# Attention scores on row tiles, one maximum per group of heads, slots normalised by ScalarE, and the first attention image laid beside the last token experts

## The chip, the cores and the metric

The kernel runs on the 8 cores of one Trainium2 chip, each core taking 8 of the 64 images. The metric is the device time of the slowest core, in microseconds (us). The engines are named as in the profile: PE (TensorE matmuls), PEld (its weight loads), DVE (VectorE), ACT (ScalarE), POOL (GpSimd) and SP (which issues transfers).

## The reference

Each image is 196 tokens of width 192. The model is four blocks with residuals:

```
h = tok(x)                                   # patches times a matrix
h = h + TTT_attention(layernorm(h))          # one gradient step per head, 12 heads of 16
h = h + experts_of_4(layernorm(h))           # argmax router, gelu MLP
h = h + attention(layernorm(h))              # the block that is changed
h = h + soft_moe(layernorm(h))               # 1024 slots, 64 experts of 16 slots
```

The third block rotates q and k (rope), takes `q @ k.T / 4` for 12 heads, masks causally, prepends a sink logit to the softmax, multiplies the weights with v and projects. The fourth block takes logits of tokens against 1024 slot vectors, one softmax over the tokens (dispatch, which makes the slots, each then layer-normalised) and one over the slots (combine, which mixes the experts' outputs back).

## The kernel before

The work of a core runs in three stages, each in a fixed order written out for every engine; engines wait for each other by semaphores, and a wait holds up everything behind it on its engine.

**Token stage** (0 to some 258 us): the first two blocks and the token experts, software-pipelined over images. `hidden(n, e)` and `output(n, e)` are the two matmuls of expert e, `gelu` on ACT lies between, `add_expert` on DVE takes the result.

**Attention and dispatch stage** (to 570 us): `body(m, n, f)` runs attention of image m beside the dispatch of image n = m - 1 and the input projection of image f = m + 1. Attention works in 4 groups of 3 heads. For group g, `scores` writes 3 PSUM banks, `peaks` (DVE) takes a negated maximum for each of two row tiles of each head and a minimum with the sink, `weights_exp` (ACT) takes 6 exponentials, `turn_scores` (PE) transposes 9 blocks, `weightsT_out` (ACT) copies them, `values` (PE) multiplies with v. q is stored as `qT[96, group, head, tokens]` with zeros outside the head's 32 partitions, so a score matmul has 96 rows of which 16 count. `values` has 32 output columns a head, and the three heads lie on different columns of the array. Dispatch works in 4 quarters of 256 slots: `logits`, `col_peaks`, `d_exp`, `turn_weights`, `d_weights_out`, `slot_sums`, `slot_stats`, a root on POOL (`slot_root`), and `slot_norm`, which writes the slots and frees the one PSUM bank of `slot_sums`. `tail` is the dispatch of the last image; it has nothing beside it.

**Expert stage** (570 us to the end): the 64 experts and the mix. It starts behind a barrier of all engines. It is not changed.

Where a helper does the work, lines are: `transposes_pe` L91, `layernorm_dve` L69 to L76, `normalise_dve` L82, `power` on POOL L1256.

## Time and profile before

| | us |
|---|---|
| median of 2 runs | 778.53 (777.96 to 779.11) |
| the profiled execution, whole | 776.49 |
| span of its slowest core, core 0 | 774.7 |
| spans of all cores | 769.0 to 774.7 |

The profile shows core 0. Busy time is the union of an engine's instructions; back-to-back matmuls overlap in it, so the distance from one start to the next is what a matmul costs. The granted clock of PE is a share of 2.4 GHz, and each moment is at 1.0 or 0.5 of it. Four times serve as marks below: PE's last transposes of image m's last group end, and `values` of group 2 begins, at 271.9 (m = 0), 308.4 (m = 1) and 531.8 (m = 7), and the dispatch logits of the last image begin at 545.4.

### The profile page before, as it was taken

What the parts mean: (1) busy time and instruction counts of PE and PEld (TensorE: products, weight loads), DVE (VectorE), ACT (ScalarE), POOL (GpSimd) and SP (SyncE); (2) the same over time, 40 slices, a digit from 0 to 9 for tenths busy, and PEclk for the clock granted to TensorE, in tenths of its full rate; (3) what the DMA queues carried; (4) which work ended last, traced back from release to release, by engine and by line L of the source; (5) the groups of instructions that cost most, each with busy time, mean ns of one, the idle gap of its engine ahead of it and who ended that gap; (6) DMA issues with size and microseconds to landing.
All of it is one profiled execution on the core that took longest, in us unless ns stands there. A gap on an engine that the chain in (4) does not pass through costs nothing. (4 is left out here: it accounts for less than half of the span.)

```text
span 774.7 us, 13640 instructions; the slowest of 8 cores (769.0 to 774.7 us)
## 1 busy us (share of the span) xinstructions
PE 702.7 (91%) x5160; PEld 630.0 (81%) x5160; DVE 484.3 (63%) x1628; ACT 322.5 (42%) x876; POOL 167.6 (22%) x141
## 2 busy tenths in 40 slices
PE   4579889999989889999999999998849999999995
PEld 3457878888878768888888888887849999999995
DVE  4347666665676558889888989897652333333325
...
GB/s 189 70 1 11 11 1 11 12 1 1 1 1 1 146 110 1 42 2 41 2 41 2 41 2 41 2 41 1 42 197 307 271 278 338 293 297 279 126 62 62
DMA packets 44859, 65.51 MB, mean 85 GB/s; under 512 B 2641, under 2 KB 35191, under 8 KB 44504
## 3 DMA queue, kind: packets, MB, share of 16 engines
...
## 5 line engine op out<-in xcount | busy, mean ns | idle before, releaser
L2189 ACT ACTIVATE exp_hid<-exp_psum,expw_vectors 128x128 f32<-128x128 f32 x192 | 51.2, 398 | 108.2 <-PE exp_psum L2089 108.2
L1550 ACT ACTIVATE ad_weights<-token_psum,ad_npk 98x98 f32<-98x98 f32 x192 | 59.8, 392 | 16.4 <-DVE ad_npk L1699 16.3
L1342 PE MATMUL token_psum<-ad_kT,ad_qT 96*98 96x196 f32 (+1 forms) x384 | 63.1, 299 | 0.0
L1256 POOL TENSOR_TENSOR ad_s_rstd<-ad_s_veps,ad_mhalf 128x2 f32<-128x2 f32 x32 | 22.3, 696 | 178.8 <-DVE ad_s_veps L1765 178.8
L2049 POOL TENSOR_TENSOR exp_y_tile<-exp_y_tile,exp_b 128x768 f32<-128x768 f32 x14 | 23.2, 1678 | 156.0 <-DMA exp_y_tile<-exp_y 156.0
L2229 DVE COPY exp_y<-exp_psum 128x384 f32<-128x384 f32 x32 | 17.8, 558 | 60.6 <-PE exp_psum L2112 60.6
L1409 PE MATMUL token_psum<-ad_d_xnT,ad_phi 96*128 96x196 f32 x256 | 52.1, 351 | 0.6 <-ACT ad_d_xnT L1575 0.6
L514 PE MATMUL token_psum<-tm_m_xnT,tm_moe 97*96 97x196 f32 (+1 forms) x256 | 51.8, 354 | 0.0
L1451 PE MATMUL token_psum<-ad_d_xn,ad_d_weights 98*128 98x193 f32 x256 | 50.6, 336 | 0.0
L528 PE MATMUL token_psum<-tm_moe,tm_hidT 97*98 97x192 f32 (+1 forms) x256 | 47.4, 326 | 3.1 <-DVE tm_acc L868 2.1
L2121 PE MATMUL exp_psum<-exp_y_tile,mix_weights 128*98 128x193 f32 x256 | 46.3, 330 | 0.7 <-DVE exp_acc L2246 0.7
L1409 PEld LDWEIGHTS token_psum<-ad_d_xnT,ad_phi 96*128 96x128 f32 x256 | 44.8, 202 | 2.1 <-ACT ad_d_xnT L1575 2.1
L2112 PE MATMUL exp_psum<-expw_w,exp_hid 128*128 128x192 f32 x264 | 46.1, 328 | 0.0
L528 PEld LDWEIGHTS token_psum<-tm_moe,tm_hidT 97*98 97x98 f32 (+1 forms) x256 | 41.1, 165 | 6.1 <-issue 5.6
L514 PEld LDWEIGHTS token_psum<-tm_m_xnT,tm_moe 97*96 97x96 f32 (+1 forms) x256 | 44.1, 177 | 2.0
L319 POOL TENSOR_TENSOR tm_zrstd<-tm_zvar,tm_mhalf 98x24 f32<-98x24 f32 x8 | 33.3, 4162 | 57.1 <-DVE tm_zvar L737 57.1
L2112 PEld LDWEIGHTS exp_psum<-expw_w,exp_hid 128*128 128x128 f32 x264 | 43.2, 190 | 0.5
L1451 PEld LDWEIGHTS token_psum<-ad_d_xn,ad_d_weights 98*128 98x128 f32 x256 | 42.1, 192 | 1.8 <-issue 1.0
L1342 PEld LDWEIGHTS token_psum<-ad_kT,ad_qT 96*98 96x98 f32 x384 | 41.5, 166 | 1.7 <-ACT ad_weightsT L1559 0.2
L2121 PEld LDWEIGHTS exp_psum<-exp_y_tile,mix_weights 128*98 128x98 f32 x256 | 41.0, 165 | 2.3 <-issue 1.0
L429 PE MATMUL token_psum<-tm_w_in,tm_xnT 96*98 96x384 f32 (+3 forms) x128 | 40.1, 464 | 2.1 <-DVEq L936 2.1
L319 POOL TENSOR_TENSOR tm_grstd<-tm_gvar,tm_mhalf 98x24 f32<-98x24 f32 x8 | 33.3, 4163 | 18.2 <-DVE tm_gvar L737 18.2
...
## 6 DMA issues: line engine op xcount, KB each, us to landing
...
```

Source lines behind the costliest of these rows:

```text
L319: nc.gpsimd.tensor_tensor(out[:], x[:], mhalf[:, 0:x.shape[1]], ALU.pow).then_inc(done, 1)
L429: mm = nc.tensor.matmul(o, xnT[f.b][0:K, c, t * TP:(t + 1) * TP], w_in[0:K, c, lo:hi], start=c == 0, stop=c == 1)
L514: mm = nc.tensor.matmul(HB[e % 2][0:DP, o * TOKENS:(o + 1) * TOKENS], w_1[0:K, c, e, o * DP:(o + 1) * DP], m_xnT[0:K, c], start=c == 0, st ...
L528: mm = nc.tensor.matmul(YB[0:TP, t * D:(t + 1) * D], hidT[e % 2][0:K, c, t * TP:(t + 1) * TP], w_2[0:K, c, e], start=c == 0, stop=c == 1)
L1342: nc.tensor.matmul(o, qT[:, g, j, t * TP:(t + 1) * TP], kT[:, g, 0:(t + 1) * TP], start=t == 0, stop=True, skip_group_check=True)
L1409: mm = nc.tensor.matmul(ps[0:128, cols_bank(n, q), s * TOKENS:(s + 1) * TOKENS], phi[:, c, (2 * q + s) * 128:(2 * q + s + 1) * 128], d_xnT ...
L1451: mm = nc.tensor.matmul(ps[0:128, sums_bank(n, q), s * (D + 1):(s + 1) * (D + 1)], d_weights[q % 2][:, t, s * 128:(s + 1) * 128], d_xn[n % ...
L1550: ins = nc.scalar.activation(weights[:, j, columns], ps[0:TP, j, columns], ACT.Exp, bias=npk[:, t, h:h + 1])
L2049: nc.gpsimd.tensor_tensor(slots, slots, b_2[:, tile].unsqueeze(1).to_broadcast([128, IMAGES // 2, D]), ALU.add).then_inc(y_ready, 1)
L2112: mm = nc.tensor.matmul(ps[0:ROWS, bank, parity * D:(parity + 1) * D], hid[k % 2][:, m, e], w_2[k % W2_BUFS][:, e, m], start=m == 0, stop= ...
L2121: mm = nc.tensor.matmul(ps[0:TP, bank, t * (D + 1):(t + 1) * (D + 1)], mix_weights[:, n, tile, tokens], y_tile[tile % Y_BUFS][:, n], start ...
L2189: ins = nc.scalar.activation(hid[k % 2][:, m, e], ps[0:128, HIDS + e, m * ROWS:(m + 1) * ROWS], ACT.Gelu, bias=b_1[:, k * GE + e, m:m + 1])
```

## The change

1. `scores`: q and k stay in one buffer `qkT[96, group, 392]`. Each head's matmul takes its own 32 partitions (rows 0, 32 or 64 of the array) and writes its own bank; the three heads of a row tile are issued one after the other, then the 6 mask matmuls. One signal a group instead of three.
2. `peaks`: one reduction over 9 blocks of a group and one small one with the sink, instead of 9 instructions.
3. `slot_norm` moves from DVE to ACT, as scale and bias; DVE makes minus the mean, POOL the product with the root.
4. `d_weights_out` and a third of `weightsT_out` (`weightsT_last`) move from ACT to DVE. The maximum over slots is taken from the kept logits in SBUF.
5. The stage is rearranged: `body(m)` holds attention of m, the end of m - 1 (`turn_back` to `project`), the dispatch of m - 1 and what is left of m - 2 (`slot_sums` 2 and 3). Image 0 is laid between the last token experts, and images 1 and 2 are begun there.
6. The token experts have four hidden buffers instead of two.

The core of the diff (of the rearranged bodies the new text only):

```diff
-        att.turn_x(0)
         output(before, 3)
-        for t, columns in ((0, 1), (1, 0), (1, 1), (0, 0)):
-            att.qkv(0, t, columns)
+        pe.wait_ge(zbT_done, IMAGES)
+        att.turn_last_qk()
+        att.scores(0, 0)
 
         m_turn_x(last)
         router(last)
         hidden(last, 0)
         hidden(last, 1)
-        att.turn_qk(0)
+        att.turn_x(1)
+        att.turn_scores(0, 0)
+        hidden(last, 2)
+        att.scores(0, 1)
+        hidden(last, 3)
         output(last, 0)
-        hidden(last, 2)
-        att.scores(0, 0)
+        att.project_v(1)
+        att.values(0, 0)
         output(last, 1)
-        hidden(last, 3)
+        att.turn_scores(0, 1)
         output(last, 2)
+        att.scores(0, 2)
+        att.values(0, 1)
+        att.project_qk(1, 0)
         output(last, 3)
-        att.body(0, None, 1, rest=True)
-        for n in range(IMAGES - 2):
-            att.body(n + 1, n, n + 2)
-        att.body(IMAGES - 1, IMAGES - 2, None)
-        att.tail(IMAGES - 1)
+        att.turn_scores(0, 2)
+        att.scores(0, 3)
+        att.values(0, 2)
+        pe.wait_ge(y_used, EXPERTS * IMAGES)
+        att.project_qk(1, 1)
+        att.turn_scores(0, 3)
+        att.values(0, 3)
+        att.turn_x(2)
+        for m in range(1, IMAGES):
+            att.body(m)
...
         def gelu(n, e):
 
             act.wait_ge(hid_psum, n.n * 4 + (e + 1))
-            if e >= 2:
-                act.wait_ge(y_psum, n.n * 4 + (e - 1))
-            nc.scalar.activation(flat(hidT[e % 2][0:DP]), HB[e % 2][0:DP, 0:DC * TOKENS], ACT.Gelu).then_inc(gelu_done, 1)
...
 
             if g == 0:
                 pe.wait_ge(qkT_done, n * 2 + 2)
+            else:
+                pe.wait_ge(pT_done, 2 * (n * GROUPS + g))
+                pe.wait_ge(pT_last, n * GROUPS + g)
+            for t, columns in ((0, slice(0, TP)), (1, slice(TP, CAUSAL))):
+                for j in range(GH):
+                    rows = slice(SLOT * j, SLOT * (j + 1))
+                    nc.tensor.matmul(ps[0:TP, j, columns], qT[rows, g, t * TP:(t + 1) * TP], kT[rows, g, 0:(t + 1) * TP],
+                                     start=t == 0, stop=True, skip_group_check=True)
             for j in range(GH):
-                h = g * GH + j
-                if h >= GH:
-                    pe.wait_ge(pT_done, n * HEADS + (h - GH + 1))
-
-                for t, o in ((0, ps[0:TP, j, 0:TP]), (1, ps[0:TP, j, TP:CAUSAL])):
-                    nc.tensor.matmul(o, qT[:, g, j, t * TP:(t + 1) * TP], kT[:, g, 0:(t + 1) * TP],
-                                     start=t == 0, stop=True, skip_group_check=True)
                 for m in (ps[0:TP, j, 0:TP], ps[0:TP, j, TOKENS:CAUSAL]):
                     mm = nc.tensor.matmul(m, ident_b[0:TP, 0:TP], mask_qk[:], start=False, stop=True, skip_group_check=True)
-                mm.then_inc(scores_psum, 1)
+            mm.then_inc(scores_psum, 1)
...
+        def body(m):
+
+            R, P, F, G = m >= 2, m >= 1, m + 1 < IMAGES, m + 2 < IMAGES
+            if P: turn_qk(m)
+            if P: turn_back(m - 1)
+            if R: spread_max(m - 2)
+            if P: scores(m, 0)
+            if R: slot_sums(m - 2, 2)
+            if P: turn_y(m - 1)
+            if F: project_v(m + 1)
+            if P: project(m - 1)
             turn_scores(m, 0)
+            if F: project_qk(m + 1, 1)
             scores(m, 1)
+            values(m, 0)
+            if F: project_qk(m + 1, 0)
+            if R: slot_sums(m - 2, 3)
+            if P: d_turn_x(m - 1)
             turn_scores(m, 1)
+            if P: logits(m - 1, 0)
             scores(m, 2)
+            values(m, 1)
+            if P: logits(m - 1, 1)
+            if P: turn_weights(m - 1, 0)
+            if P: logits(m - 1, 2)
             turn_scores(m, 2)
+            if P: slot_sums(m - 1, 0)
             scores(m, 3)
+            if P: logits(m - 1, 3)
+            if P: turn_weights(m - 1, 1)
+            values(m, 2)
             turn_scores(m, 3)
+            if P: turn_weights(m - 1, 2)
+            if P: slot_sums(m - 1, 1)
             values(m, 3)
+            if P: turn_weights(m - 1, 3
...
+        def slot_norm(n, q):
+
+            act.wait_ge(s_shift_done, n * 4 + q + 1)
+            if q == 0 and n > 0:
+                act.wait_ge(stored, n * 16)
+            for s in range(2):
+                ins = nc.scalar.activation(slot_in[:, 2 * q + s], ps[0:128, sums_bank(n, q), s * (D + 1):s * (D + 1) + D],
+                                           ACT.Identity, bias=s_shift[q % 2][:, s:s + 1], scale=s_rstd[q % 2][:, s:s + 1])
+            ins.then_inc(slots_done, 1)
...
         def peaks(n, g):
 
-            for j in range(GH):
-                h = g * GH + j
-                dve.wait_ge(scores_psum, n * HEADS + (h + 1))
-                nc.vector.tensor_reduce(peak[:, 0, h:h + 1], ps[0:TP, j, 0:TP], AX_X, ALU.max, negate=True)
-                nc.vector.tensor_reduce(peak[:, 1, h:h + 1], ps[0:TP, j, TP:CAUSAL], AX_X, ALU.max, negate=True).then_inc(peaks_read, 1)
-                dve.wait_ge(peaks_read, n * HEADS + (h + 1))
-                nc.vector.tensor_tensor(npk[:, :, h], peak[:, :, h], neg_sinks[:, h:h + 1].to_broadcast([TP, TT]),
-                                        ALU.min).then_inc(npk_done, 1)
+            group = slice(g * GH, (g + 1) * GH)
+            dve.wait_ge(scores_psum, n * GROUPS + g + 1)
+            nc.vector.tensor_reduce(peak[:, group, 2:2 + CAUSAL // TP], ps[0:TP, 0:GH, 0:CAUSAL].rearrange("p h (b k) -> p h b k", k=TP),
+                                    AX_X, ALU.max, negate=True).then_inc(peaks_read, 1)
+            dve.wait_ge(peaks_read, n * GROUPS + g + 1)
+            nc.vector.tensor_reduce(npk[:, group], peak[:, group].rearrange("p h (t b) -> p h t b", t=TT), AX_X,
+                                    ALU.min).then_inc(npk_done, 1)
...
+        def weightsT_last(n, g):
+
+            if n * GROUPS + g >= 2:
+                dve.wait_ge(pv_done, n * GROUPS + g - 1)
+            dve.wait_ge(pT_psum, n * HEADS + (g + 1) * GH)
+            nc.vector.tensor_copy(weightsT[g % 2][:, GH - 1], ps[0:TP, GH - 1, 0:CAUSAL]).then_inc(pT_last, 1)
...
+        def tokens_max(n, q):
+
+            tiles = mix_weights[:, n]
+            dve.wait_ge(logits_kept, n * 4 + q + 1)
+            if q > 1:
+                dve.wait_ge(max_steps, n * MAX_STEPS + q - 1)
+            nc.vector.tensor_tensor(max_pair[:], tiles[:, 0:2] if q == 1 else max_pair[:], tiles[:, 2 * q:2 * q + 2],
+                                    ALU.max).then_inc(max_steps, 1)
+            if q == QUARTERS - 1:
+                dve.wait_ge(max_steps, n * MAX_STEPS + 3)
+                nc.vector.tensor_tensor(max_all[:], max_pair[:, 0], max_pair[:, 1], ALU.max).then_inc(max_all_done, 1)
+
+        def d_weights_out(n, q):
+
+            dve.wait_ge(rows_psum, n * 4 + (q + 1))
+            if q >= 2:
+                dve.wait_ge(slots_psum, n * 4 + (q - 1))
+            nc.vector.tensor_copy(d_weights[q % 2][:].rearrange("p t s -> p (t s)"), ps[0:TP, rows_bank(n, q), 0:TT * QW]).then_inc(d_weights_done, 1)
+
...
+            if F: rotate_terms(m + 1, 0)
+            if F: rotate_sums(m + 1)
+            weightsT_last(m, 1)
+            if R: slot_stats(m - 2, 3)
+            if P: col_peaks(m - 1, 0)
             peaks(m, 2)
+            if P: col_peaks(m - 1, 1)
+            if P: d_weights_out(m - 1, 0)
+            if G: layernorm(m + 2, front)
+            if P: col_peaks(m - 1, 2)
+            weightsT_last(m, 2)
+            if P: tokens_max(m - 1, 1)
+            if P: slot_stats(m - 1, 0)
             peaks(m, 3)
             sink_shift(m)
+            if P: col_peaks(m - 1, 3)
+            if P: d_weights_out(m - 1, 1)
+            if G: normalise(m + 2)
+            if P: tokens_max(m - 1, 2)
+            weightsT_last(m, 3)
+            if P: d_weights_out(m - 1, 2)
+            if P: tokens_max(m - 1, 3)
+            if P: d_weights_out(m - 1, 3)
+            if P: rows_max(m - 1)
+            if P: slot_stats(m - 1, 1)
```

How instructions move, at three places. Columns: line, operation, output<-inputs, shape, and in brackets the semaphores waited for.

**Place 1.** DVE, the last maxima of image 0. `ad_peak` and `ad_npk` are the maxima, `ad_rot_c`, `ad_att_weights` and `ad_qk` the rotation of image 1. Before:

```order
L1697 TENSOR_REDUCE ad_peak<-token_psum 98x1
L1699 TENSOR_TENSOR ad_npk<-ad_peak,ad_neg_sinks 98x2 [waits ad_peaks_read]
L1696 TENSOR_REDUCE ad_peak<-token_psum 98x1 [waits ad_scores_psum]
L1697 TENSOR_REDUCE ad_peak<-token_psum 98x1
L1699 TENSOR_TENSOR ad_npk<-ad_peak,ad_neg_sinks 98x2 [waits ad_peaks_read]
L1696 TENSOR_REDUCE ad_peak<-token_psum 98x1 [waits ad_scores_psum]
L1697 TENSOR_REDUCE ad_peak<-token_psum 98x1
L1699 TENSOR_TENSOR ad_npk<-ad_peak,ad_neg_sinks 98x2 [waits ad_peaks_read]
L1716 TENSOR_TENSOR ad_sink_w<-ad_npk,ad_token_rows 98x24 [waits ad_npk_done]
```

Changed:

```order
L1805 TENSOR_REDUCE ad_peak<-token_psum 98x3x3 [waits ad_scores_psum]
L1808 TENSOR_REDUCE ad_npk<-ad_peak 98x6 [waits ad_peaks_read]
L1785 TENSOR_TENSOR ad_rot_c<-token_psum,ad_token_rows 98x384 [waits ad_qkv_psum]
L1787 TENSOR_TENSOR ad_att_weights<-token_psum,ad_token_rows 98x192 x2
L892 SCALAR_TENSOR_TENSOR h<-token_psum,tm_chosen,tm_acc 98x192 [waits tm_y_used,tm_y_psum]
L892 SCALAR_TENSOR_TENSOR h<-token_psum,tm_chosen,tm_acc 98x192
L69 BN_STATS ad_stats<-h 98x6 x2
L1816 COPY ad_weightsT<-token_psum 98x294 [waits ad_pT_psum,ad_pv_done]
L1785 TENSOR_TENSOR ad_rot_c<-token_psum,ad_token_rows 98x384 [waits ad_qkv_psum]
L1787 TENSOR_TENSOR ad_att_weights<-token_psum,ad_token_rows 98x192 x2
L1797 TENSOR_TENSOR ad_qk<-ad_rot_c,ad_att_weights 98x24x16 [waits ad_qkT_psum,ad_rot_steps]
L1797 TENSOR_TENSOR ad_qk<-ad_rot_c,ad_att_weights 98x24x16
L1805 TENSOR_REDUCE ad_peak<-token_psum 98x3x3 [waits ad_scores_psum]
```

The rotation of image 1, which waits for its projection (`ad_qkv_psum`), now stands ahead of the last maxima.

**Place 2.** DVE, the seam between two images in the middle of the stage. `ad_row_max` and `ad_diag_max` belong to the combine, `ad_s_stats` to `ad_s_veps` to `slot_stats`, `ad_den` to the end of attention. Before:

```order
L1773 TENSOR_SCALAR ad_slot_in<-token_psum,ad_s_mv,ad_s_rstd 128x192 [waits ad_s_rstd_done]
L1773 TENSOR_SCALAR ad_slot_in<-token_psum,ad_s_mv,ad_s_rstd 128x192
L1799 TENSOR_REDUCE ad_row_max<-token_psum 98x2 [waits ad_maxT_psum]
L1803 TENSOR_SCALAR ad_diag_max<-ident,ad_row_max 98x98 [waits ad_dis_steps]
L1803 TENSOR_SCALAR ad_diag_max<-ident,ad_row_max 98x98
L1723 TENSOR_TENSOR ad_den<-token_psum,ad_sink_w 98x24 [waits ad_sink_done,ad_y_back]
L1725 RECIPROCAL ad_den<-ad_den 98x24 [waits ad_att_steps]
L1728 TENSOR_TENSOR ad_y<-token_psum,ad_den 98x192 [waits ad_att_steps]
L1728 TENSOR_TENSOR ad_y<-token_psum,ad_den 98x192
```

Changed:

```order
L1883 COPY ad_d_weights<-token_psum 98x512 [waits ad_slots_psum,ad_rows_psum]
L1924 TENSOR_REDUCE ad_row_max<-token_psum 98x2 [waits ad_turn_psum]
L1928 TENSOR_SCALAR ad_diag_max<-ident,ad_row_max 98x98 [waits ad_max_steps]
L1928 TENSOR_SCALAR ad_diag_max<-ident,ad_row_max 98x98
L1891 BN_STATS ad_s_stats<-token_psum 128x6 [waits ad_slots_psum]
L1891 BN_STATS ad_s_stats<-token_psum 128x6
L1892 COPY ad_s_den<-token_psum 128x2
L1894 TENSOR_TENSOR ad_s_den<-ad_s_den 128x2 [waits ad_slot_steps]
L1896 BN_AGGR ad_s_mv<-ad_s_stats 128x2 x2
L1899 TENSOR_SCALAR ad_s_less<-ad_s_mv 128x2 [waits ad_slot_steps]
L1900 SCALAR_TENSOR_TENSOR ad_s_veps<-ad_s_den,ad_s_mv 128x2
L1822 COPY ad_qkT<-token_psum 96x392 [waits ad_qkT_psum]
```

The copy of the dispatch weights, the maxima and the statistics of quarter 1 now stand ahead of `ad_qkT`, the copy that the next image's scores wait for.

**Place 3.** PE, the last image, from the spread of the maxima to the first logits (`ad_phi`). `ad_d_weights` are `slot_sums` of image 6, `ad_yT` is the output projection of image 7. Before:

```order
L1438 MATMUL token_psum<-ad_diag_max,ad_ones 128x98 [waits ad_diag_done]
L1438 MATMUL token_psum<-ad_diag_max,ad_ones 128x98
L1391 MATMUL token_psum<-ad_att_weights,ad_yT 98x192 [waits ad_yT_done]
L1391 MATMUL token_psum<-ad_att_weights,ad_yT 98x192 x3
L1451 MATMUL token_psum<-ad_d_xn,ad_d_weights 128x193 [waits ad_slots_done,ad_d_weights_done]
L1451 MATMUL token_psum<-ad_d_xn,ad_d_weights 128x193
L91 MATMUL token_psum<-ident,ad_d_xn 96x98 [waits ad_d_xn_done]
L91 MATMUL token_psum<-ident,ad_d_xn 96x98 x3
L1451 MATMUL token_psum<-ad_d_xn,ad_d_weights 128x193 [waits ad_slots_done,ad_d_weights_done]
L1451 MATMUL token_psum<-ad_d_xn,ad_d_weights 128x193
L1409 MATMUL token_psum<-ad_d_xnT,ad_phi 128x196 [waits ad_d_xnT_done]
```

Changed:

```order
L1560 MATMUL token_psum<-ad_d_xn,ad_d_weights 128x193 [waits ad_slots_done,ad_d_weights_done]
L1560 MATMUL token_psum<-ad_d_xn,ad_d_weights 128x193 x3
L91 MATMUL token_psum<-ident,ad_y 96x98 [waits ad_d_weights_done,ad_y_done]
L91 MATMUL token_psum<-ident,ad_y 96x98 x3
L1560 MATMUL token_psum<-ad_d_xn,ad_d_weights 128x193 [waits ad_slots_done,ad_d_weights_done]
L1560 MATMUL token_psum<-ad_d_xn,ad_d_weights 128x193 x3
L1494 MATMUL token_psum<-ad_att_weights,ad_yT 98x192 [waits ad_yT_done]
L1494 MATMUL token_psum<-ad_att_weights,ad_yT 98x192 x3
L91 MATMUL token_psum<-ident,ad_d_xn 96x98 [waits ad_d_xn_done]
L91 MATMUL token_psum<-ident,ad_d_xn 96x98 x3
L1519 MATMUL token_psum<-ad_d_xnT,ad_phi 128x196 [waits ad_mix_arg,ad_d_xnT_done]
```

Two whole `slot_sums`, each waiting for `ad_slots_done`, now stand ahead of the projection of the last image.

## Rows read from the trace of the kernel before

**Rows 1.** The page's first line, and its part 1: busy time, share, instructions.

```profile
span 774.7 us, 13640 instructions; the slowest of 8 cores (769.0 to 774.7 us)
...
PE 702.7 (91%) x5160; PEld 630.0 (81%) x5160; DVE 484.3 (63%) x1628; ACT 322.5 (42%) x876; POOL 167.6 (22%) x141
```

**Rows 2.** Busy time by stretch, core 0: stretch, length, each engine's busy us, clock.

```profile
213.10:271.90 58.80, 51.93 (x374) 45.17 (x373) 37.90 (x140) 22.63 (x57) 9.12 (x8) 1.00 0.18 53
...
308.40:345.60 37.20, 36.42 (x302) 31.68 (x302) 32.82 (x120) 23.72 (x66) 4.18 (x6) 1.00 0.06 22
531.80:545.40 13.60, 8.98 (x67) 7.36 (x67) 8.29 (x27) 4.46 (x9) 1.39 (x2) 0.87 0.01 2
545.40:570.50 25.10, 16.70 (x87) 16.06 (x87) 17.60 (x58) 8.15 (x17) 3.48 (x5) 0.77 0.27 95
```

**Rows 3.** Timeline of PE inside one image: start, length, engine, line, operation.

```profile
334.60 0.92 PE L1354 MATMUL token_psum<-ident,ad_weights 98*98 98x98 f32 x9
335.45 0.55 PE L1366 MATMUL token_psum<-ad_weightsT,ad_v 98*32 98x196 f32 x6
335.81 0.36 PE L1367 MATMUL token_psum<-ad_weightsT,ad_v 98*32 98x98 f32 x6
336.10 0.75 PE L1342 MATMUL token_psum<-ad_kT,ad_qT 96*98 96x98 f32 x4
336.68 0.26 PE L1345 MATMUL token_psum<-ad_mask_qk,ad_ident_b 98*98 98x98 bf16 x2
...
338.05 1.54 PE L1451 MATMUL token_psum<-ad_d_xn,ad_d_weights 98*128 98x193 f32 x8
```

**Rows 4.** The chain of waits in the last stage: start, length, what.

```profile
593.63 2.68 PE exp_psum L2083 x24
596.31 1.54 PE exp_psum L2089 x24
```

**Rows 5.** DVE's groups within one image, 348.2 to 385.4.

```profile
L1697 DVE TENSOR_REDUCE ad_peak<-token_psum 98x1 f32<-98x196 f32 x12 | 4.2, 352 | 0.0
L1773 DVE TENSOR_SCALAR ad_slot_in<-token_psum,ad_s_mv,ad_s_rstd 128x192 f32<-128x192 f32 x9 | 3.9, 474 | 2.4 <-POOL ad_s_rstd L1256 2.4
...
L1744 DVE TENSOR_REDUCE ad_max_q<-token_psum 128x196 f32<-128x392 f32 x4 | 2.2, 562 | 0.0
```

**Rows 6.** Groups of POOL in the same image, of ACT over the whole span.

```profile
L1256 POOL TENSOR_TENSOR ad_s_rstd<-ad_s_veps,ad_mhalf 128x2 f32<-128x2 f32 x4 | 2.8, 696 | 22.2 <-DVE ad_s_veps L1765 22.2
...
L1550 ACT ACT_TABLE_LOAD x1 | 1.3, 1283 | 0.0
```

**Rows 7.** Timeline of DVE, then of ACT, within one image.

```profile
357.90 1.03 DVE L1681 TENSOR_TENSOR ad_qk<-ad_rot_c,ad_att_weights 98x384 f32<-98x384 f32 x2
358.85 0.62 DVE L1757 BATCH_NORM_STATS2 ad_s_stats<-token_psum 128x6 f32<-128x192 f32 x2
...
359.92 0.16 DVE L1765 SCALAR_TENSOR_TENSOR ad_s_veps<-ad_s_den,ad_s_mv 128x2 f32<-128x2 f32 x1
...
365.99 1.76 ACT L1550 ACTIVATE ad_weights<-token_psum,ad_npk 98x98 f32<-98x98 f32 x6
```

**Rows 8.** Timeline of PE: last token images and the first attention image.

```profile
213.12 1.50 PE L451 MATMUL token_psum<-tm_xnT,tm_ttt_weights 97*96 97x196 f32 x8
...
236.89 4.05 PE L1315 MATMUL token_psum<-ad_w_in,ad_xnT 97*98 97x192 f32 x16
...
271.90 0.55 PE L1366 MATMUL token_psum<-ad_weightsT,ad_v 98*32 98x196 f32 x6
...
308.38 0.55 PE L1366 MATMUL token_psum<-ad_weightsT,ad_v 98*32 98x196 f32 x6
```

**Rows 9.** Timeline of PE: end of the last attention image, its dispatch.

```profile
531.84 0.55 PE L1366 MATMUL token_psum<-ad_weightsT,ad_v 98*32 98x196 f32 x6
...
538.20 2.76 PE L1391 MATMUL token_psum<-ad_att_weights,ad_yT 97*98 97x192 f32 x8
...
545.40 0.97 PE L1409 MATMUL token_psum<-ad_d_xnT,ad_phi 96*128 96x196 f32 x2
```

619 lines of the change are left out of this document (328 added, 291 removed).

## The prediction, as put on record before the changed kernel ran

> **What bounds the kernel now.** I read the page's busy shares first, then the windows between the marks, then the timeline inside one image. The page gives PE 91%, DVE 63%, ACT 42% [rows 1]. By stretch [rows 2] an image in the middle of the stage takes 37.2 us, from one mark to the next, with PE busy 36.42, DVE 32.82, ACT 23.72 at clock 1.00. So PE is the bound there, its waits are 0.7 us an image, and DVE is 4.4 us behind. The last image has slack (8.98 of 13.6 busy, clock 0.87), and so has the dispatch after it (16.70 of 25.10, clock 0.77). I split the span at the marks 271.9, 308.4, 531.8 and 545.4 and take each part by itself; the token stage ahead of 213 and the expert stage behind 570.5 stay.
>
> **Scores.** A group is 3 x (one head's fp32 part, 0.58, from 336.10 to 336.68, and two masks), 336.10 to 338.05 = 1.95 us with the next work [rows 3]. After the change the three fp32 parts lie on different rows. What three heads cost side by side before is no row for rows of the array, but there are two near ones: `values` puts three heads on different columns and does 98 columns a head in 0.36 us [rows 3], which is near one head's time; and the experts' 64-row pairs on different rows take 1.54 us where 24 full ones take 2.68, 0.57 of it, not far from half [rows 4]. The row pairs are the nearest. I take 0.58 for the three, 3 x 0.09 for the masks, and a change of the array's shape on either side. Such a change is seen between the 9 transposes and `values`: those begin 0.85 us after the transposes [rows 3], and 9 transposes at 0.085 are 0.76, so 0.09 each. The group is 0.58 + 0.27 + 0.2 = 1.05, a gain of 0.9, 3.6 an image. Bounds: 0.85 (no price for the shape) and 2.2 (nothing side by side, and the changes paid).
> The Trainium skill, "TensorEngine Tiling (Array Packing)", section Key Properties, says that a change of tiling mode drains TensorE; an estimate from it, with a whole further matmul lost each way (0.15, so 0.3 a group), makes the total some 10 us higher. By "TensorE: Matmul & The Clock Gate" of the Trainium skill, section Measured speedup vs the span model, four row tiles gave 3.07x, not 4x; an estimate from it for the fp32 part of three heads is 0.75 instead of 0.58, some 5 us over 32 groups. The rows show 0.09 for a change, and 0.57 instead of 0.50 for a pair, so the first isn't borne out and the second in part.
>
> **DVE, ACT, POOL.** Per image DVE loses the single peaks (4.2 us in the 196-wide ones [rows 5], half as wide ones 3 and the 12 minima of 0.16, an operation as small as [rows 7]'s last: 9 in all). A group's new peaks go over 882 elements; by the 0.56 of 392 elements [rows 5] that is 1.26, with the small one 1.35, 5.4 an image. It also loses `slot_norm` 3.9, one of q and k's two copies, and half of the maxima of 2.2 [rows 5]. It gains four copies of dispatch weights (512 elements by the same row 0.7 each), four third-copies (294) of 0.42, and minus the mean (0.16 each). 32.8 becomes about 28. ACT gives up those copies and takes 8 normalisations of some 0.35 (the exponentials of 98 elements are 1.76 / 6 = 0.29 [rows 7]): 22 to 23. POOL adds four short products. None is the bound by its sum; all lie beside PE. What counts is where PE now waits.
>
> **The seam (place 2).** `turn_qk` and `scores(m, 0)` now need DVE back to back. Ahead of the copy to `ad_qkT` stand a weights copy 0.7, the maxima 0.8 (196 elements and two multiplications, by the rate above), and the statistics, 358.85 to 360.08 = 1.2 [rows 7]; PE has the transposes of q and k, `turn_back` and `spread_max` in front, about 2 us. I charge PE 0.3 (for the copy) and 0.5 (for `ad_qkT`). The last `turn_scores` of an image waits for the last peaks, which now stand behind `tokens_max` and `slot_stats` of quarter 0: 0.55 + 1.2 + peaks 1.35 and the first two of six exponentials 0.6 = 3.7, against 3.35 of PE work between (eight logit matmuls by [rows 3]'s eight 1.54, turned weights about 1.1, `values` 0.7): 0.35. Together 1.15 in place of 0.7.
> Period: 37.2 - 3.6 - 0.7 + 1.15 = 34.05; with a little for the other shape changes 34.2. Six periods from m = 1 to m = 7 give 6 x -3.0 = **-18**.
>
> **The front (place 1).** To the first mark PE takes on the projection and turning of image 1: 4.05 [rows 8] and 0.4 for transposes, and saves 3.6 in scores: +0.8. Against that stand handoffs with PE idle: `ad_peak` of group 3 now waits behind the rotation of image 1, and that behind its projection. From the projection's end: rotation 1.0 (as its sums), its sums 1.03, peaks 1.3, exponentials 1.76 [rows 7] = 5.1, of which PE fills some 0.5: +4.5. ACT changes between gelu and exp twice more, 1.28 a load [rows 6], half of it hidden: +1. The mark goes from 271.9 to about 278: **+6**. The stretch to the next mark, 36.5 before, has 3.6 less of scores, no projection of image 1 (4.4) and, of the dispatch of image 0, `slot_sums` 2 and 3 are put off; against it stand 2.5 of waits and the start on image 2: about 30, so 308 against 308.4. Front in all **-0.4**.
>
> **The tail (place 3).** From 531.8 to 545.4 PE had 9 us of work. It now also has `slot_sums` 2 and 3 of image 6, 8 matmuls, 1.54 at full clock [rows 3] and some 3 at half, and the transposes put off by a body. The second `slot_sums` waits for the norm of the first: statistics 1.2 + root 0.70 [rows 6] + product and two ACT instructions 1.0 = 2.9, and the output projection (2.76 at half clock [rows 9]) stands behind it. +6, and +1.5 for clock lost in these waits. The dispatch to 570.5 is the same work, 25.1, +-3.
>
> **Sum.** -0.4 - 18 + 6 + 1.5 = -10.9. The profiled execution took 776.49 and becomes 765.6; the median shown, 778.53, is 2.0 higher. Forecast on the median's scale: **768 us**. The expert stage is left at its time; its price if the barrier leaves PE idle longer is a few tenths.
>
> **Rivals.**
> *The new waits are hidden.* DVE has 5 us less work an image, so the queued copies may be done before PE comes. The period is then 33.2 (x6 = -24), the front costs 3 less, the tail 2 less and nothing of the clock: -24 - 3.4 + 4 = -23, 755 us. For it: DVE busy would be 28 of 33. Against it: the order written puts seven new DVE steps ahead of copies that PE needs.
> *Handoffs through DVE pace each image.* If the seam costs not 0.8 but the whole 2.7 of copy, maxima and statistics, the period is 36, six are -7, and the total is -0.4 - 7 + 6 + 1.5 = 0, 778; with a front 1 less, as its place 1 is the same chain, 777. For it: before the change DVE is 32.82 of 37.20 busy [rows 2] and POOL's root holds it 2.4 us [rows 5]; against it, that hold is gone, as ACT takes the norm.
> *Row tiles don't run side by side* (this ends on the other side). The change then doesn't do what it says: a group takes 2.2 with the shape changes, 0.25 more than before. Six images are 6 x (0.25 x 4 + 0.45) = +9, the front +5, the tail +6: +20, 798 us. It decides from 1.4 a group (no gain left), and passes 2% slower at about 1.9. Against it: the pairs of [rows 4].
>
> **How the numbers follow.** Forecast 0.50; waits hidden 0.27; DVE paces 0.16; tiles in turn 0.07. The forecast's own range is 761 to 774 (0.2 a group on either side is 6 us; front and tail +-3). To hold 8 in 10 I go a little past the centre of the first rival and past that of the second: 753 to 780; outside lie some 0.10 of the first, 0.03 of the second and the 0.07 of the third. A measurement here tells 2% from no change, 763.0 and 794.1. Faster by more: the hidden case nearly whole, and a tenth of the forecast's, 0.30. Slower: 0.06. Within: 0.64.
>
> **What will show it.** In the profile after, the distance from the first fp32 score matmul of a group to the next work: 1.05 (1.0 to 1.25 right; near 2 means tiles in turn). From mark to mark in the middle: 34.2, and PE's waits 1.2, most ended by DVE copies (`ad_qkT`, dispatch weights) and by ACT's last exponentials. First mark near 278, with one idle stretch of some 4 to 5 us ahead of the last `turn_scores` of image 0; second near 308. Eighth mark near 513.5, logits of the last image some 20 later, with PE waiting for `ad_slots_done` ahead of its second `slot_sums`; 25 from there to the experts. DVE busy 27 to 29 an image. Clock 1.00 in the middle, and no lower than 0.77 in the tail.
> I am wrong if the seam's waits are longer than 3 us an image (second rival), if they are under 0.4 (first), or if the front's idle stretch makes the clock fall to 0.5 for the matmuls behind it, which would cost up to 5 us more there: the two stretches at the end, in which PE waits, show 0.87 and 0.77 [rows 2].

## The result, and the profile after

The changed kernel took 781.35 us (median of 11 runs), the kernel before 777.61 us (10 runs). The ratio is 1.0053, with an interval of 1.0039 to 1.0067: slower, by half a per cent. Ratios leave out the executions in which one die showed a lower clock than the other and took longer. The profiled execution took 781.64 us, its cores 775.7 to 779.9 us. Forecast were 768 us and a range of 753 to 780.

The page of the changed kernel, its first line, busy times and clock by slice (against [rows 1]):

```profile
span 779.9 us, 13601 instructions; the slowest of 8 cores (775.7 to 779.9 us)
PE 695.5 (89%) x5160; PEld 609.3 (78%) x5160; DVE 454.0 (58%) x1416; ACT 311.6 (40%) x854; POOL 173.3 (22%) x174
...
PEclk9778999999978959999999999995769999999998
```

Every engine but POOL has less to do, and yet the span is longer. PE's clock has a hollow in the slice that begins at 273 us (a single 5), and a longer one from 526 us (5, 7, 6). The windows of core 0 show where, one line each for front, second stretch, one image in the middle, tail and dispatch (against [rows 2]). The first begins at the transposes behind `project_q`; from `project_q` itself (210.05), as in [rows 2], it is 77.15 us:

```profile
213.70:287.20 73.50, 63.93 (x396) 51.88 (x396) 36.68 (x112) 23.88 (x57) 7.52 (x6) 0.79 0.15 42
287.20:319.00 31.80, 30.36 (x264) 24.43 (x265) 20.79 (x60) 15.94 (x49) 2.29 (x4) 0.90 0.16 61
319.00:352.80 33.80, 33.07 (x305) 27.46 (x303) 28.91 (x93) 21.98 (x64) 4.97 (x10) 1.00 0.06 25
...
521.30:546.50 25.20, 14.90 (x77) 12.32 (x75) 11.87 (x46) 6.94 (x17) 3.45 (x7) 0.65 0.00 0
546.50:573.60 27.10, 18.96 (x86) 17.49 (x86) 13.71 (x48) 10.21 (x23) 4.17 (x8) 0.75 0.25 88
```

An image in the middle takes 33.8 us instead of 37.2, and PE is 33.07 of it busy at full clock. But the front has a clock of 0.79 (0.80 from `project_q` on) where it had 1.00, and the tail takes 25.2 us instead of 13.6, with PE busy 14.9 and a clock of 0.65.

For all kernels I took the same marks on each core from the trace, and give the median of the eight cores. "Front" is from `project_q` of the last token image to the last transposes of image 0, "second" from there to those of image 1, "middle" to those of image 7, "tail" to the last image's logits, "dispatch" to the first expert work. The last column is the ratio of the timed runs to the kernel before, which was timed beside each of them, with its interval. A mark differs by up to 0.4 us with the instruction that is taken for it.

| kernel | front | second | middle | tail | dispatch | experts | ratio |
|---|---|---|---|---|---|---|---|
| before | 58.5 | 36.5 | 223.4 | 13.9 | 23.3 | 204.0 | 1 |
| changed | 73.4 | 32.2 | 202.2 | 25.3 | 27.3 | 205.3 | 1.0053 (1.0039 to 1.0067) |
| tiles_only | 61.7 | 43.6 | 225.4 | 13.8 | 23.5 | 204.9 | 1.0128 (1.0029 to 1.0226) |
| tiles_peaks | 63.8 | 46.7 | 237.7 | 12.6 | 23.2 | 204.1 | 1.0411 (1.0375 to 1.0447) |
| heads_in_turn | 83.6 | 41.7 | 285.8 | 24.5 | 27.6 | 204.2 | 1.1381 (1.1357 to 1.1404) |
| less_cover | 71.5 | 37.5 | 225.2 | 27.0 | 27.6 | 203.9 | 1.0444 (1.0408 to 1.0479) |
| tail_order | 71.4 | 35.4 | 202.3 | 19.4 | 24.3 | 208.4 | 0.9998 (0.9956 to 1.0039) |
| front_peaks | 67.0 | 36.4 | 202.2 | 24.5 | 27.6 | 205.8 | 1.0022 (0.9982 to 1.0062) |
| front_norm | 67.4 | 35.7 | 202.3 | 24.5 | 27.7 | 207.9 | 1.0067 (1.0031 to 1.0103) |
| fill_front | 68.7 | 29.7 | 202.2 | 24.2 | 27.2 | 205.2 | 0.9981 (0.9966 to 0.9996) |
| combined | 64.9 | 35.6 | 202.2 | 19.9 | 24.2 | 204.9 | 0.9881 (0.9865 to 0.9897) |
| comb_fill | 63.1 | 30.7 | 202.2 | 19.4 | 27.0 | 203.7 | 0.9809 (0.9781 to 0.9836) |
| comb_order | 62.3 | 30.4 | 202.2 | 20.4 | 24.0 | 203.8 | 0.9809 (0.9785 to 0.9833) |
| comb_order_fill | 59.7 | 30.4 | 202.2 | 19.4 | 23.8 | 203.8 | 0.9771 (0.9748 to 0.9795) |

So the change is +14.9 - 4.3 - 21.2 + 11.4 + 4.0 + 1.3 = +6.1 us: a gain of 21 in the middle, and 27 lost at its two ends and behind. This sum is of one execution of each; the timed medians differ by 3.7.

**The scores**, timeline of PE in the changed kernel (against [rows 3]):

```profile
326.17 0.76 PE L1429 MATMUL token_psum<-ad_qkT 32*98 32x98 f32 x12 [0.24 <-DVE ad_qkT L1822]
326.85 0.47 PE L1433 MATMUL token_psum<-ad_mask_qk,ad_ident_b 98*98 98x98 bf16 x6
327.31 1.55 PE L1560 MATMUL token_psum<-ad_d_xn,ad_d_weights 98*128 98x193 f32 x8
```

Three heads' fp32 matmuls take 0.68 us, their masks 0.46: 1.14 us in this group, instead of 1.95. The image's other three groups take 0.99 to 1.09 (from 333.80, 340.81 and 347.94).

**The front**, what PE waited for from 210 to 287 us, and the timeline at place 1, of all engines:

```profile
PE token_psum L1442 <- ACT ad_weights L1660: 4.6, 2, 4.1
PE token_psum L91 <- DVE tm_m_xn L82: 2.1, 1, 2.1
PE token_psum L1429 <- DVE ad_weightsT L1816: 1.6, 1, 1.6
```

```profile
278.35 2.88 PE L1372 MATMUL token_psum<-ad_w_in,ad_xnT 97*98 97x384 f32 x4
...
281.27 0.56 DVE L1785 TENSOR_TENSOR ad_rot_c<-token_psum,ad_token_rows 98x384 f32<-98x384 f32 x1 [5.59 <-PE token_psum L1372]
...
282.39 1.03 DVE L1797 TENSOR_TENSOR ad_qk<-ad_rot_c,ad_att_weights 98x384 f32<-98x384 f32 x2
283.33 1.07 DVE L1805 TENSOR_REDUCE ad_peak<-token_psum 98x9 f32<-98x882 f32 x1
...
285.36 1.82 PE L1442 MATMUL token_psum<-ident,ad_weights 98*98 98x98 f32 x9 [4.13 <-ACT ad_weights L1660]
```

The chain that was forecast is there, link by link: projection, rotation, its sums, maxima, exponentials, and PE idle for 4.13 us. What stands beside it is the length of the matmuls: the four `L1372` of 384 columns take 2.88 us here, twice the 1.46 us that they take in the middle.

**The tail**, timeline of PE (against [rows 9] and place 3):

```profile
529.59 2.91 PE L1560 MATMUL token_psum<-ad_d_xn,ad_d_weights 98*128 98x193 f32 x8 [2.62 <-ACT ad_slot_in L1707]
532.29 0.86 PE L91 MATMUL token_psum<-ident,ad_y 98*96 98x98 f32 x4
535.99 2.91 PE L1560 MATMUL token_psum<-ad_d_xn,ad_d_weights 98*128 98x193 f32 x8 [2.83 <-ACT ad_slot_in L1707]
538.69 2.77 PE L1494 MATMUL token_psum<-ad_att_weights,ad_yT 97*98 97x192 f32 x8
545.04 0.89 PE L91 MATMUL token_psum<-ident,ad_d_xn 98*96 98x98 f32 x4 [3.58 <-DVE ad_d_xn L82]
```

Both `slot_sums` wait for a norm, and all these lines run at half clock; the projection begins 17 us after the last transposes, where it was 6.4 before [rows 9].

### The profile page after: what moved, and what is told of

Read it like the earlier page. It is cut to its first block and busy times, and to the rows that moved or that the text cites. A ratio compares the mean times of both kernels' runs of the same rounds, so it can differ in the third digit from the quotient of the medians.

```text
span 779.9 us, 13601 instructions; the slowest of 8 cores (775.7 to 779.9 us)
## 1 busy us (share of the span) xinstructions
PE 695.5 (89%) x5160; PEld 609.3 (78%) x5160; DVE 454.0 (58%) x1416; ACT 311.6 (40%) x854; POOL 173.3 (22%) x174
## 5 line engine op out<-in xcount | busy, mean ns | idle before, releaser
L1660 ACT ACTIVATE ad_weights<-token_psum,ad_npk 98x98 f32<-98x98 f32 x192 | 56.2, 398 | 36.2 <-DVE ad_npk L1808 36.1
L1560 PE MATMUL token_psum<-ad_d_xn,ad_d_weights 98*128 98x193 f32 x256 | 52.9, 352 | 5.8 <-ACT ad_slot_in L1707 5.5
L2180 POOL TENSOR_TENSOR exp_y_tile<-exp_y_tile,exp_b 128x768 f32<-128x768 f32 x14 | 23.2, 1678 | 156.4 <-DMA exp_y_tile<-exp_y 156.4
L513 PE MATMUL token_psum<-tm_m_xnT,tm_moe 97*96 97x196 f32 (+1 forms) x256 | 56.8, 377 | 0.0
L1560 PEld LDWEIGHTS token_psum<-ad_d_xn,ad_d_weights 98*128 98x128 f32 x256 | 45.1, 204 | 10.1 <-issue 8.2
L513 PEld LDWEIGHTS token_psum<-tm_m_xnT,tm_moe 97*96 97x96 f32 (+1 forms) x256 | 47.2, 190 | 3.1 <-issue 0.3
L1442 PE MATMUL token_psum<-ident,ad_weights 98*98 98x98 f32 x288 | 35.0, 256 | 7.2 <-ACT ad_weights L1660 5.5
L1442 PEld LDWEIGHTS token_psum<-ident,ad_weights 98*98 98x98 f32 x288 | 26.5, 129 | 15.0 <-ACT ad_weights L1660 13.1
L1805 DVE TENSOR_REDUCE ad_peak<-token_psum 98x9 f32<-98x882 f32 x32 | 34.4, 1074 | 6.2 <-PE token_psum L1433 6.2
```

The source lines that it names most:

```text
L513: mm = nc.tensor.matmul(HB[e % 2][0:DP, o * TOKENS:(o + 1) * TOKENS], w_1[0:K, c, e, o * DP:(o + 1) * DP], m_xnT[0:K, c], start=c == 0, st ...
L1442: mm = nc.tensor.transpose(ps[0:TP, j, columns], weights[:, j, columns], ident[0:TP, 0:TP])
L1560: mm = nc.tensor.matmul(ps[0:128, sums_bank(n, q), s * (D + 1):(s + 1) * (D + 1)], d_weights[q % 2][:, t, s * 128:(s + 1) * 128], d_xn[n % ...
L1660: ins = nc.scalar.activation(weights[:, j, columns], ps[0:TP, j, columns], ACT.Exp, bias=npk[:, h, t:t + 1])
L1805: nc.vector.tensor_reduce(peak[:, group, 2:2 + CAUSAL // TP], ps[0:TP, 0:GH, 0:CAUSAL].rearrange("p h (b k) -> p h b k", k=TP), AX_X, ALU. ...
```

## The experiments

**Row tiles alone.** Are the tiles enough? The edit, in the kernel before:

```diff
             for t, columns in ((0, slice(0, TP)), (1, slice(TP, CAUSAL))):
+                for j in range(GH):
+                    rows = slice(SLOT * j, SLOT * (j + 1))
+                    nc.tensor.matmul(ps[0:TP, j, columns], qT[rows, g, j, ...], kT[rows, g, ...], ...)
+            for j in range(GH):      # then the masks, with one signal a head as before
```

The wait for the copies of the group before now stands once, ahead of all three heads; the trace shows no idle time at it.

> The kernel before with one edit: a group's three heads are issued side by side on rows 0, 32 and 64, then its masks; everything else, the order too, stays. Theory A (the scores' gain is real and PE sets the pace, so nothing else of the change was needed for it): a group's scores take 1.14 us as in the changed kernel instead of 1.95, 3.2 us an image less; the period falls from 37.2 to about 34.5 and the time to 755 to 760 us (0.975). Rival B (the old order's DVE, 32.8 us busy an image, and its single peaks behind each head can't follow): the period stays at 36 or more, 768 to 775 us, and PE's waits for DVE and ACT grow by 2 us an image.

Theory A fell: 225.4 us in the middle, 2 more than before. B's period holds (37.6 us), its time doesn't: the ratio is 1.0128, worse than either had it, as front and second stretch are 10.3 us longer, with the clock down to 0.54 (core 3, 260 to 280 us). PE's timeline in one group of it, core 3:

```profile
408.92 0.76 PE L1341 MATMUL token_psum<-ad_kT,ad_qT 32*98 32x98 f32 x12
409.60 0.47 PE L1345 MATMUL token_psum<-ad_mask_qk,ad_ident_b 98*98 98x98 bf16 x6
409.91 1.54 PE L1451 MATMUL token_psum<-ad_d_xn,ad_d_weights 98*128 98x193 f32 x8
411.49 1.01 PE L1354 MATMUL token_psum<-ident,ad_weights 98*98 98x98 f32 x6
412.67 0.46 PE L1354 MATMUL token_psum<-ident,ad_weights 98*98 98x98 f32 x3 [0.18 <-ACT ad_weights L1550]
412.97 0.60 PE L1423 MATMUL token_psum<-ident,ad_col_weights 128*98 128x128 f32 x4
```

The scores are done in 0.99 us. But the nine transposes, 0.76 us elsewhere, now take 1.48 us (411.49 to 412.97), as they are fed one head at a time by ACT's exponentials. Before, the later heads' matmuls stood over the maxima of the first. The gain has become a wait: over 190 us of the middle PE waits 30 times for `ad_weights`, 5.2 us in all, and in the kernel before, over the same stretch, the trace shows no such wait.

**With one maximum a group as well.** `tiles_only` with the changed kernel's `peaks`, npk's layout and its waits.

> tiles_only and, added to it, one reduction for a group's nine blocks and one with the sinks, in the old order. In tiles_only the middle took 225.4 us for six images although a group's scores cost 0.85 us less, with PE waiting 0.2 us for the exponentials at each head's transposes. Theory A (the old order has only 1.54 us of other PE work between a group's scores and its transposes, too little for the chain of maxima and exponentials that now starts for all three heads at the group's end): the middle stays at 223 to 232 us. Rival B (it was DVE's twelve single maxima): 205 to 212 us for the six images, the time 765 us.

237.7 us: theory A, and beyond its range. The group's one reduction lets the first exponential start later, and only the 1.54 us stand there to cover it. PE's waits for `ad_weights` in 180 us of the middle (core 0) are 11.6 us, 17 of them, at clock 1.00.

**The cover taken away.** In the changed kernel, on PE alone:

```diff
-            scores(m, 3)
             if P: logits(m - 1, 3)
             if P: turn_weights(m - 1, 1)
+            scores(m, 3)
             values(m, 2)
```

> The changed kernel with one move on PE in every image: the last logits and a turned quarter (2.1 us) stand ahead of the scores of the last group instead of between these and their transposes. No work is added. Theory A (what makes row tiles pay here is the PE work that the new order has between a group's scores and its transposes, since maxima and exponentials of all three heads only start at the group's end): the transposes now wait 1.5 to 2.5 us for the exponentials, the six middle images take 211 to 217 us instead of 202.2, and the time is 790 us. Rival B (the middle is PE's work and nothing else): 202 to 204 us and 781 us.

225.2 us: theory A, by twice its size. One image of it on core 4, two of PE's waits (427 to 464 us), and its window; then the wait and what runs behind it, an image earlier:

```profile
PE token_psum L1442 <- ACT ad_weights L1660: 1.4, 1, 1.4
PE token_psum L1519 <- ACT ad_col_weights L1697: 0.4, 1, 0.4
...
427.00:464.00 37.00, 34.42 (x303) 28.83 (x302) 28.75 (x92) 21.75 (x63) 4.68 (x11) 0.95 0.06 22
...
395.50 1.56 PE L1442 MATMUL token_psum<-ident,ad_weights 98*98 98x98 f32 x9 [1.42 <-ACT ad_weights L1660]
396.89 0.82 PE L1533 MATMUL token_psum<-ident,ad_col_weights 128*98 128x128 f32 x4
397.50 2.90 PE L1560 MATMUL token_psum<-ad_d_xn,ad_d_weights 98*128 98x193 f32 x8
```

These two waits are 1.8 us and the image is 3.8 us longer; beside them the clock has gone from 1.00 to 0.95 or less, and behind the wait of 1.42 us eight matmuls take 2.90 us instead of 1.55. All three runs say the same: what makes row tiles pay in this kernel is the work between a group's scores and its transposes, which only the new order has (2.6 to 4.3 us of PE work, against 1.54; in [rows 3] the 1.54 of `slot_sums`). In `less_cover` the last group has 0.65 us left of it. No run has the new order with the old scores, so how the middle's 21 us divide is told by a sum only: a group's scores are some 0.8 us shorter, so 24 of them some 20 us.

**Heads in turn.** The matmuls of each head followed by its masks, the tiles kept:

```diff
+            for j in range(GH):
+                rows = slice(SLOT * j, SLOT * (j + 1))
-            for t, columns in ((0, slice(0, TP)), (1, slice(TP, CAUSAL))):
-                for j in range(GH):
-                    rows = slice(SLOT * j, SLOT * (j + 1))
+                for t, columns in ((0, slice(0, TP)), (1, slice(TP, CAUSAL))):
...
-            for j in range(GH):
```

> The changed kernel with each head's two matmuls followed by its own two masks, so that no two heads' matmuls stand next to each other; the 32-row tiles and all else stay. Theory A (the gain of a group is that different rows run at once): a group takes 1.95 to 2.3 us instead of 1.14, 24 groups of the six middle images make the stretch from T1 to T7 some 20 to 27 us longer (222 to 230). Rival B (a 32-row matmul is shorter by itself): the group stays below 1.5 us and the stretch below 212.

```profile
356.37 0.74 PE L1429 MATMUL token_psum<-ad_qkT 32*98 32x98 f32 x4
357.04 0.29 PE L1432 MATMUL token_psum<-ad_mask_qk,ad_ident_b 98*98 98x98 bf16 x2
357.26 0.74 PE L1429 MATMUL token_psum<-ad_qkT 32*98 32x98 f32 x4
...
400.00:500.00 100.00, 98.87 (x638) 78.96 (x636) 61.38 (x196) 48.14 (x133) 11.47 (x23) 0.83 0.04 17
```

Theory A in its mechanism, but at three to four times its price. One head's fp32 part takes 0.67 us, as long as all three side by side (0.68): the concurrency is whole. A head with its masks is 0.89 us, where it was 0.65 in [rows 3]; I put the 0.24 down to two changes of shape, as nothing else was added between the heads. The group is 2.83 us (2.68 in one at full clock throughout), the middle 285.8 us. Of the 83.6 us more than in the changed kernel, 24 groups x 1.69 are 41; the other half is clock, 0.83, in a stretch where PE was busy 98.87 of 100 us (core 7; the other cores 0.79 to 0.84).

**The tail's order.** On PE (DVE, ACT and POOL likewise):

```diff
             spread_max(n - 1)
-            slot_sums(n - 1, 2)
             turn_y(n)
-            slot_sums(n - 1, 3)
             project(n)
+            slot_sums(n - 1, 2)
             d_turn_x(n)
+            slot_sums(n - 1, 3)
```

> The changed kernel with its tail in another order: the last image's transposes and projection stand ahead of slot_sums 2 and 3 of image 6 on PE, and the statistics and normalisations of these behind its residual on DVE and POOL. Theory A (in the tail the projection waits behind two handoffs DVE, POOL, ACT, PE of slot_sums, with PE idle 2.6 and 2.8 us and then at half clock): from the last transposes to the last logits 25.2 becomes 15 to 17 us, the time 771 to 774 us (ratio to before 0.992 to 0.996). Rival B (the tail is long because more work was put off into it, not by its order): 22 to 25 us, 779 to 782 us in all.

Theory A in part. The tail took 19.4 us instead of 25.3, and the dispatch 24.3 instead of 27.3, though no line of the latter was moved. 8.9 us are more than the waits for norms had been (5.4). Its windows, core 4: tail, then dispatch:

```profile
518.00:537.40 19.40, 13.35 (x78) 11.38 (x76) 10.74 (x38) 6.74 (x16) 2.54 (x5) 0.81 0.00 0
537.40:561.50 24.10, 15.56 (x88) 14.21 (x87) 14.94 (x56) 10.26 (x23) 5.05 (x10) 0.85 0.28 99
```

The clock is 0.81 and 0.85, against 0.65 and 0.75. The expected 15 to 17 us weren't reached: the two chains of the last image itself (statistics and `ad_y` 1.6 us, `ad_d_xn` 2.0 us) remain. The timed ratio, 0.9998, missed the expected 0.992 to 0.996; it fell only by 0.0055, with a wide interval, and the expert stage was longer on some cores of this run (208.4); within `combined` the same tail comes with 204.9.

**The last maxima first** (place 1 undone, on DVE alone):

```diff
         att.weightsT_last(0, 2)
+        att.peaks(0, 3)
+        att.sink_shift(0)
         att.rotate_terms(1, 1)
         att.rotate_sums(1)
-        att.peaks(0, 3)
-        att.sink_shift(0)
```

> The changed kernel with one move on DVE: the last maxima of image 0 and the sink's shift stand ahead of the rotation of image 1. Theory A (this queue made the 4.1 us wait and the clock's fall behind it): the wait is gone, the clock at 276 to 293 us stays higher, the first mark comes 5 to 8 us sooner and the time is 773 to 776 us. Rival B (the rotation is then late instead, and turn_qk of image 1 waits for it as long): the second mark moves by less than 2 us, 779 to 781 us. Rival C (the clock falls anyway, as the weights' transfers begin there): 4 us gained in the wait, but the clock in 276 to 293 stays 0.5.

PE's timeline, core 0:

```profile
270.62 0.76 PE L1429 MATMUL token_psum<-ad_qkT 32*98 32x98 f32 x12 [1.56 <-DVE ad_weightsT L1816]
...
271.71 0.89 PE L1459 MATMUL token_psum<-ad_weightsT,ad_v 98*32 98x196 f32 x6
...
279.02 0.89 PE L1459 MATMUL token_psum<-ad_weightsT,ad_v 98*32 98x196 f32 x6 [1.82 <-DVE ad_weightsT L1816]
```

The wait of 4.1 us is gone and the first mark 6.4 us sooner, but the second stretch takes 4.2 us more: 2.2 us are left, and the timed ratio, 1.0022, can't be told from the changed kernel's 1.0053. The clock had fallen by 271.71 (0.89 for the work that takes 0.55 at full clock), behind the wait of 1.56 us, as in the changed kernel (the same 0.89 at 277.21, behind the same wait), where it has fallen before the long wait begins. So the long wait isn't what made it fall; it was ended at a place where the next wait (1.82 us) took over. That is nearest to C, but for its reason.

**The first layernorm behind** (`att.layernorm(0)` one step later on DVE, behind `m_normalise`):

> The changed kernel with one move on DVE: the statistics of attention's first layernorm stand behind the normalisation that PE's next transposes wait for, as before the change. Theory A (these 1.3 us made PE's wait at 213 us 2.15 instead of 1.2 us, and the longer wait let the clock fall until 225 us): the wait is 1.2 us, the clock in 213.7 to 225.3 is 1.0 instead of 0.56, and the time is 4 to 6 us less than the changed kernel's, 775 to 777 us. Rival B (the clock falls there for another reason): only the 1 us of the wait, 780 us.

Half of theory A: the wait is 1.2 us, the clock behind it 1.00, and the first mark 6 us sooner, but the second stretch gives 3.5 of them back, so that 2.5 us are left. The timed ratio, 1.0067, shows no gain at all; the 2.5 us of the trace are not confirmed by it.

**Waits filled.** In the changed kernel, in three waits of PE (5, 4 and 12 times):

```diff
+        for _ in range(12):
+            nc.tensor.matmul(HB[1][0:DP, 0:TOKENS], w_qT[0:DP, 1, 0:DP], xnT[last.b][0:DP, 1], start=True, stop=True)
         att.turn_scores(0, 3)
```

> The changed kernel with matmuls whose result nobody reads, put into three waits of PE in the front: 5 of 196 columns ahead of the transposes at 213 us, 4 ahead of scores(0, 3), 12 ahead of turn_scores(0, 3), into a free bank. They do no work; where the clock is full they fit into the waits (0.33 us each). Theory A (the waits themselves let the clock fall, and half of the front's loss is clock, not waiting): the clock in 213.7 to 225.3 rises from 0.56 or 0.85 to 1.0 and in 276 to 293 from 0.5 to 0.9 or more, and the second mark comes 5 to 9 us sooner although PE does more. Rival B (the clock falls for another reason, as for the 32-row matmuls or the transfers of the expert weights): the clock is as before, the fillers take twice as long at half clock and the second mark comes 2 to 5 us later.

Theory A. The same windows as in the changed kernel (clock 0.56 and 0.51 on core 0 there), core 0:

```profile
213.70:225.30 11.60, 11.60 (x76) 10.33 (x75) 9.99 (x29) 3.69 (x8) 1.07 (x1) 1.00 0.01 1
276.00:293.00 17.00, 15.93 (x138) 12.31 (x136) 8.89 (x25) 7.22 (x22) 0.69 (x1) 0.90 0.46 140
```

With more work for PE and nothing ahead of any wait made shorter, front and second stretch are 98.4 us instead of 105.6: some 7.2 us of the loss there were clock, and waits let it fall. All cores show it (0.90 to 1.00 instead of 0.50 to 0.65 from 276 to 293 us). The expert weights' transfers run at the same time in both, so they are not its cause. The ratio goes from 1.0053 to 0.9981, which is 5.6 us.

**Put together**: first the three moves (front, norm, tail).

> The three moves together: the tail's order, the last maxima of image 0 first, the first layernorm's statistics behind the normalisation. If they add up as their traces say (5 from the tail and 3 from the dispatch behind it, 2 to 3 from each move in the front), the core's median span is 13 us below the changed kernel's and the time 765 to 769 us, 0.985 of before. Rival: the front's two moves buy the same thing (the clock falls once in either case), and the sum is 9 us, 772 us.

0.9881, the cores' median span 13.4 us below the changed kernel's; theory and rival differ in 4 us, and it came out with the theory. But the dispatch's part of it isn't the tail's doing. Two cores of this one execution, the same instructions, core 4 and then core 5:

```profile
532.90:557.10 24.20, 15.59 (x88) 14.23 (x87) 14.93 (x56) 10.27 (x23) 5.04 (x10) 0.85 0.29 99
532.30:559.90 27.60, 18.97 (x88) 17.82 (x87) 15.11 (x56) 10.28 (x23) 5.04 (x10) 0.75 0.26 86
```

PE's idle time is 8.6 us in both. The 3.4 us between them are the length of its matmuls at the one clock and the other. Six of the eight cores have the shorter dispatch here, all eight in `tail_order`, and only one in `comb_fill` below, with the same order in tail and dispatch.

**On top of it**, fillers (`comb_fill`), more moves (`comb_order`), and both (`comb_order_fill`). The moves:

```diff
-        att.layernorm(2)
         att.weightsT_last(0, 2)
+        att.layernorm(2)
...
         att.rotate_terms(1, 1)
+        att.weightsT_last(0, 3)
         att.rotate_sums(1)
         att.normalise(2)
-        att.weightsT_last(0, 3)
```

and, in the last dispatch, all four `d_exp` ahead of the first `slot_norm` on ACT, and `col_peaks` of quarter 3 ahead of the statistics on DVE.

> combined, and matmuls that nobody reads in five waits of the front: 3 ahead of the transposes at 211 us, 3 ahead of turn_zb, 3 ahead of scores(0, 0), 4 ahead of scores(0, 3), 5 ahead of values(0, 3), into free banks. Theory A (the waits let the clock fall; in combined it is 0.77 at 240 to 255 us and 0.5 at 270 to 285): both stretches go to 0.95 or more and the second mark comes 7 to 10 us sooner, 758 to 761 us. Rival B (at most one of the two falls is from waits): 3 to 4 us sooner, 764 us.

> combined, and more moves on DVE and ACT without fillers: weightsT_last(0, 2) ahead of the layernorm of image 2, weightsT_last(0, 3) ahead of the rotation's sums, and in the last dispatch the exponentials of quarter 3 ahead of slot_norm 0 on ACT and the column maxima of quarter 3 ahead of the statistics on DVE. Expected from the waits in the trace of combined (1.56 and 1.82 us in the front, 2.65 us ahead of the turned quarter 2 of the last image): 2 to 3 us in the front, or 6 if the clock stays up without these waits, and 2 us in the dispatch: 760 to 763 us. Rival: the dispatch is paced by slot_norm and the clock, and gains nothing.

> comb_order with fillers in the same five places (2 and 3 in the last two). If waits and clock are the whole loss of the front, the second mark comes 9 to 12 us sooner than in combined and the time is 754 to 758 us, 0.973 of before. Rival: with the moves the fillers have no wait left to fill at two places and cost their own 0.33 us each; then no better than the better of comb_fill and comb_order.

Fillers or moves alone each give 0.9809, 7 to 8 us in front and second stretch; both together 0.9771. `comb_fill` lies between its theories: of the two falls of the clock only the one at 270 to 285 us went (1.00 instead of 0.50, core 4), the one at 240 to 255 stayed at 0.77. `comb_order` has the expected time, 762.89 us, but from the front alone. `comb_order_fill` has its second mark 10.4 us sooner, as expected, and with 759.17 us just misses 754 to 758. In the last, the clock of core 4 from 211 to 300 us is full:

```profile
211.00:270.00 59.00, 55.92 (x425) 46.05 (x426) 37.61 (x119) 23.63 (x58) 9.12 (x8) 1.00 0.09 30
270.00:300.00 30.00, 28.45 (x269) 22.50 (x270) 22.06 (x65) 16.70 (x51) 2.28 (x4) 1.00 0.31 107
```

Its front and second stretch are 90.1 us, against 95.0 before and 105.6 changed, with the same work as the change and the fillers on top. The moves in the dispatch bought nothing (24.2 to 24.0): the 2.65 us wait for the exponentials went, and waits of 1.0, 0.6, 0.5 and 0.5 us for slots, maxima and copies came. That guess failed in the median; all eight cores of both kernels with these moves have the short dispatch, but as the order of the tail alone has it too at times, this shows no gain. At 759.17 us against 777.11, `comb_order_fill` beats both kernels.

## Why the prediction was wrong

**Scores: right.** 0.99 to 1.14 us against 1.05. The fp32 part is 0.68 where I took 0.58, the masks with what I charged for a change of shape 0.46 in the group shown, where I took 0.37. A change of shape costs some 0.12 us (0.24 for two, `heads_in_turn`), near the 0.09 that I had. "TensorEngine Tiling (Array Packing)" of the Trainium skill, section Key Properties, says that such a change drains TensorE; the trace agrees that it costs something, these 0.12 us. The estimate from "TensorE: Matmul & The Clock Gate" of the Trainium skill, section Measured speedup vs the span model, 0.75 for three heads, was above the measured 0.68; my 0.58 was below.

**The middle: near in its size**, -21.2 us, halfway from the forecast's -18 to the hidden case's -24; period 33.8 (34.2). Waits at the seam are 0.32 and 0.24 us, less than the 0.8 charged. But the reason I gave was too simple, and the size owes something to luck: I counted PE's work and named PE the bound, as if shorter scores were worth their 3.6 us in any order, and looked at the cover of one group only, the last. In the old order the tiles give nothing; that the new order covers all four groups was not part of my sum.

**The front: this is the step that failed.** I had +6 and then 30 for the second stretch, -0.4 in all; it is +14.9 and 32.2, +10.6 in all. The idle chain at place 1 was right (4.13 us against 4.5), and so were the two more table loads on ACT (18 instead of 16). Missing was the clock: 7.2 us by `fill_front`. I had named its fall as a way to be wrong, at up to 5 us, and put it at nothing in the sum, out of the cases' chances too. I also tied it to the long idle stretch, and it falls behind the 1.56 us wait ahead of that one. The rest is smaller waits: the first layernorm's statistics ahead of the normalisation that PE waits for (2.15 instead of 1.2 us), `weightsT_last` behind a layernorm (1.56 us), and those that take over when one is removed.

**The tail: mechanism right, term too small.** +6 and 1.5 of clock, against +11.4; this is the second part of the miss. I priced the wait of the second `slot_sums` and not that of the first (2.62 us), and kept the half clock for one part of a stretch that has it nearly throughout (0.65). I had the clock no lower than 0.77.

**The dispatch** was to stay at 25.1 +-3 on core 0 and became 27.1; by the cores' median it is +4.0. Some 3 of these are clock, as the two cores of `combined` show. What decides between 24.2 and 27.6 us stays open: with the repaired tail ahead of it both occur. Nor does a run say where the 1.3 us of the expert stage come from.

**The rivals.** None had this outcome: a gain in the middle that is lost at the ends. The one that ended slower had the wrong price too: its mechanism, tiles one after another, costs 14% in this order (1.1381), not 798 us, as the clock falls with it.
